# A first block with its own order of work, whole-image filters in it, and a gate stage with two batches in one list of jobs

**Profiler page.** The page is one execution under the profiler, slowest core; times in us unless marked ns, Lnnn a source line. Parts: engine busy times, 40 slices in busy tenths (PEclk is TensorE's granted clock), DMA queues, the critical chain, the costliest instruction groups (busy, mean ns, idle before and its releaser), DMA issues. The chain is left out here.

```text
span 9991.7 us, 112363 instructions
## 1 busy us (share of the span) xinstructions
PE 3961.1 (40%) x43340; PEld 2769.1 (28%) x43340; DVE 5742.4 (57%) x6835; ACT 1417.6 (14%) x2586; POOL 4491.6 (45%) x4748
## 2 busy tenths in 40 slices
PE   5014000015024015014042000265645666999996
PEld 3002000002013003012022000143424453788884
DVE  5378855588855688856666555434333332555554
ACT  1010000000001000001010000112112111444441
POOL 0177777777767777767777777400000000000000
PEclk6556555555555555555555555556676665999998
DMA  2634473434473434473433333220061113222225
GB/s 35 111 111 127 118 179 111 121 111 125 120 176 108 125 111 124 118 175 108 123 109 114 112 111 112 68 44 0 28 190 26 25 25 122 61 67 67 66 66 163
DMA packets 964001, 1001.35 MB, mean 100 GB/s; under 512 B 415958, under 2 KB 793596, under 8 KB 961788
## 3 DMA queue, kind: packets, MB, share of 16 engines
q0 software_dynamic: 221184, 604.27, 20.7%
q1 hardware_dynamic: 698156, 350.61, 14.8%
q10 hardware_dynamic: 44240, 40.35, 1.5%
HBM read 797.85 MB, written 190.61 MB: 99 GB/s over the span
## 5 line engine op out<-in xcount | busy, mean ns | idle before, releaser
L442 POOL DMA_INDIRECT l_rec<-records,l_row x4608 | 4435.4, 963 | 1941.9 <-issue 1396.4
L578 PE MATMUL l_pso<-l_id,l_att_t 128*128 128x128 f32 x128 | 60.8, 475 | 4639.2 <-DVE l_att_t L891 4639.2
L876 DVE TENSOR_TENSOR l_rec<-l_rec,l_psv 128x4608 f32<-128x4608 f32 x128 | 634.1, 4954 | 1374.1 <-DMA l_rec<-records,l_row 1371.0
L578 PEld LDWEIGHTS l_pso<-l_id,l_att_t 128*128 128x128 f32 x128 | 23.3, 182 | 4684.3 <-DVE l_att_t L891 4684.3
L891 DVE TENSOR_REDUCE l_att_t<-l_rec 128x128 f32<-128x4608 f32 x128 | 1004.2, 7845 | 4.4
L2071 DVE COPY l3p_mix<-l3p_ps 128x512 f32<-128x512 f32 x1024 | 659.8, 686 | 575.2 <-PE l3p_ps L1947 575.2
L2033 ACT ACTIVATE l3p_mix<-l3p_ps 128x512 f32<-128x512 f32 x1024 | 556.7, 596 | 661.2 <-PE l3p_ps L1947 661.2
L889 DVE TENSOR_TENSOR l_rec<-l_rec,l_psv 128x4608 f32<-128x4608 f32 x128 | 634.0, 4953 | 4.4
L877 DVE TENSOR_REDUCE l_dots<-l_rec 128x144 f32<-128x4608 f32 x128 | 633.9, 4953 | 4.4
L1947 PE MATMUL l3p_ps<-l3p_psi,l3p_ms 32*128 32x128 f32 x16384 | 611.1, 283 | 20.2 <-DVE l3p_mix L2071 16.6
L1897 POOL MEMSET l3p_xs<- 128x4096 f32 x1 | 3.5, 3511 | 1266.3 <-POOLq L55 1266.3
(11 more groups left out here) (347 smaller groups left out, 7342.2 us busy)
## 6 DMA issues: line engine op xcount, KB each, us to landing
l_rec<-records,l_row POOLq DMA_INDIRECT x4608
records<-l_area SPq DMA_DIRECT2D x128, 512.0 KB, 10.1
l2b_w<-l_w SPq DMA_DIRECT2D x32, 1024.0 KB, 12.1
l_row<-meta SPq DMA_DIRECT2D x128, 154.0 KB, 2.7
l_area<-x SPq DMA_DIRECT2D x16, 1024.0 KB, 11.4
l_x_hat<-l3t_xout ACTq DMA_DIRECT2D x4, 4096.0 KB, 16.1
l3p_xin<-l_x_hat SPq DMA_DIRECT2D x128, 128.0 KB, 3.1
l_y_raw<-l3p_yr SPq DMA_DIRECT2D x64, 256.0 KB, 3.5
```

Source lines behind the costliest of these rows:

```text
L442: pool.indirect_dma_start(out=rec[s % 2][:, k, :], out_offset=None, in_=records[b].rearrange("o g y x c d -> (o g y x) (c d)"), in_offset= ...
L578: pe.transpose(ps_a, att_t[:, :], id_s[:, :]).then_inc(s_att, 1)
L876: step(dve.tensor_tensor(keys, keys, asked.broadcast_to([P, GROUPS, TAPS * CORNERS, HC]), ALU.mult))
```

**Timings so far.**

| what | us |
|---|---|
| median of 3 runs (lowest, highest) | 9996.0 (9992.55, 10000.22) |
| the profiled execution, by its own time | 9993.42 |
| its span in the profile | 9991.7 |
| first gather (start) | 453.36 |
| attention with gathers, 453 to 6408: GpSimd busy in 4608 gathers | 4435.45 |
| the same: idle before gathers, put down to issue / to VectorE's sums (21 times) | 1396.4 / 84.4 |
| gate stage, 6632 to 7222: length | 590.00 |
| the same: TensorE / VectorE / ScalarE busy | 357.90 / 237.04 / 101.31 |
| granted TensorE clock, whole span | 0.626 |

**Computes.**

```python
# layer 0, per batch: group norm, then
qkv = x @ w_qkv + b_qkv
qkv = conv2d(qkv, w_dw, padding=1, groups=3 * c) + b_dw        # 3x3, one filter per channel
mask = sigmoid(conv1x1(pconv(q_img, pconv_mask_w), w_mask, b_mask))
off = conv1x1(pconv(q_img, pconv_off_w[i]), w_off[i], b_off[i])  # per group i of 4
k, v = deform_sample(k_img, off, mask), deform_sample(v_img, off, mask)  # 9 points, 4 corners each
out = softmax(q . k) . v @ w_proj + b_proj

# layer 2, first half, on t = tokens (4 x 4096 x 128)
n = layernorm(t)
q, k, v = n @ Wq + bq, n @ Wk + bk, n @ Wv + bv
t = t + q * sum(k * v, axis=1)                  # one vector of 128 per batch
n = layernorm(t)
probs = softmax(n @ gate_w.T + gate_b, axis=1)  # over the 4096 tokens, for each of 64 experts
vals, idx = top_k(probs, 8)
pooled = einsum(gathered tokens of idx, vals)
```

**Patch.** Batch 0 of `points` has its own list of TensorE's jobs: keys and values are turned before the offset products (in the other batches, after the points). Its three images are filtered one after the other on all 4096 columns in SBUF; its values' image and its turned keys and values lie in the gather buffers, and its records are stored before its indexes and weights. For the other batches the 32 stores of records are cut into four parts in different gaps. In layer 1 some small operands move to PSUM. In the gate stage, one list of jobs holds all four batches, with two sets of buffers; the loop over pairs and its counted waits go. The bias of the mixed values is one product of 512 columns per bank, ahead of four products, in place of one of 128 columns for each of the four.

```diff
+        v_img0 = rec[1][:, :, :].rearrange("p k d -> p (k d)")[:, 0:N]
+        kv_t0 = rec[0][:, :, :].rearrange("p k d -> p (k d)")[:, 0:2 * N].rearrange("p (t g a d) -> p t g a d", g=GROUPS, a=2, d=HC)
...
+        beside = opening + [("offs", g, 9 + g // 4) for g in range(NG)]
+        beside += [("kt", g, 14) for g in range(NG)] + [("vt", g, 17) for g in range(NG)]
+        alone = opening + [("kt", g, 9) for g in range(NG)] + [("vt", g, 10) for g in range(NG)] + [("offs", g, 11) for g in range(NG)]
...
+                if b == 0:
+                    sp.wait_ge(a_act, PA)
+                    for part in range(4):
+                        keep(b, part)
                 sp.wait_ge(a_meta, b + 1)
                 sp.dma_start(meta[b:b + 1, :, :, 0:GT].rearrange("o t p m -> (o p) t m"), index).then_inc(a_mst, 16)
...
+            def keep(b, part):
+                half, dy = part // 2, part % 2
+                kept = kv_t if b else kv_t0
+                for dx in range(2):
+                    for g in range(GROUPS):
...
-                for _ in range(10):
+                for gap in range(10):
+                    if b + 2 < BATCH and gap < 3:
+                        keep(b + 2, gap + 1)
                     yield
...
+            def filtered_whole(f, dst):
+                to = dst.rearrange("p (a b) -> p a b", b=W)
+                for t in range(TAPS):
+                    win = pads[f][:, t // 3:t // 3 + H, t % 3:t % 3 + W]
+                    if t == 0:
+                        step_a(dve.tensor_scalar(to, win, wd_s[:, f, 0:1], bd_s[:, f:f + 1], ALU.mult, ALU.add))
+                    else:
+                        step_a(dve.scalar_tensor_tensor(to, win, wd_s[:, f, t:t + 1], to, ALU.mult, ALU.add))
...
+                if b == 0:
+                    for f in range(3):
+                        filtered_whole(f, img[f])
+                        if f == 0:
+                            step_a(dve.memset(pads[0][2 * HC:3 * HC, 1:1 + H, W - 1], 0.0))
+                        dve.sem_inc(a_dw, 1)
...
+        jobs = first(0) + mixed(0) + first(1) + gated(0) + mixed(1) + first(2) + gated(1) + mixed(2)
+        jobs += first(3) + turned(0) + gated(2) + mixed(3) + gated(3) + turned(1)
...
-                        for t in range(4):
-                            i = 4 * g + t
-                            pe.matmul(bank[:, t * P:t * P + P], chan[:, i * P:i * P + P], wkv[:, :], start=True, stop=False)
-                            last = pe.matmul(bank[:, t * P:t * P + P], ones[:, :], brow[:, :], start=False, stop=True)
+                    pe.matmul(bank[:, :], ones[:, :], brow[:, :, :].rearrange("p t c -> p (t c)"), start=True, stop=False)
+                    for t in range(4):
+                        i = 4 * g + t
+                        last = pe.matmul(bank[:, t * P:t * P + P], chan[b % 2][:, i * P:i * P + P], wkv[:, :], start=False, stop=t == 3)
...
+            one(0)
+            values(0)
+            folded(0)
+            one(1)
+            added(0)
+            two(0)
+            values(1)
+            one(2)
+            folded(1)
+            added(1)
+            two(1)
+            values(2)
+            one(3)
+            folded(2)
+            added(2)
+            chosen(0)
+            values(3)
+            summed(0)
+            two(2)
+            folded(3)
+            added(3)
+            two(3)
+            chosen(1)
+            summed(1)
```

More of the change, by code:

```diff
@@ L283, in first_layers, with plan, taken, after @@
         PG, LG = 19, 11
[L284 to L295, removed]
+        opening = [("x", g, 0) for g in range(NG)]
+        opening += [("qkv", (f, g), 1) for f in range(3) for g in range(NG)]
+        opening += [("qt", g, 6) for g in range(NG)]
+        opening += [(kind, g, 7 + g // 4) for g in range(NG) for kind in ("off4", "offm")]
+        beside = opening + [("offs", g, 9 + g // 4) for g in range(NG)]
+        beside += [("kt", g, 14) for g in range(NG)] + [("vt", g, 17) for g in range(NG)]
+        alone = opening + [("kt", g, 9) for g in range(NG)] + [("vt", g, 10) for g in range(NG)] + [("offs", g, 11) for g in range(NG)]
+        PJ, PA = len(beside), len(beside) - NG
+        def plan(b):
+            return alone if b == 0 else beside
+        def taken(jobs, n):
+            return sum(1 for j in jobs[:n] if j[0] != "offs")
+        def after(jobs, kind):
+            return max(n for n, j in enumerate(jobs) if j[0] == kind) + 1
         lj = [("x", g, 0) for g in range(NG)] + [("k", g, 1) for g in range(NG)]
@@ L345, in points @@
                     yield
-                sp.wait_ge(a_act, b * PA + p_act[p_end("qt")])
+                sp.wait_ge(a_act, b * PA + taken(plan(b), after(plan(b), "qt")))
                 sp.dma_start(meta[b:b + 1, :, :, QUERY:META].rearrange("o t p m -> (o p) t m"), qry).then_inc(a_qst, 16)
@@ L355, in points @@
                 sp.wait_ge(a_act, (b + 1) * PA)
[L356 to L363, removed]
-                yield
+                keep(b, 0)
+                yield
+                if b == 1:
+                    for part in range(1, 4):
+                        keep(b, part)
+                        yield
+            def keep(b, part):
[3 more added lines that the diff above has]
+                    for g in range(GROUPS):
+                        y0 = 1 - dy + half
+                        dst = records[b][:, g, y0:y0 + H - 1:2, 1 - dx:1 - dx + W, 2 * dy + dx, :].rearrange("o t x d -> (o x) t d")
+                        src = kept[W * half:W * half + W, :, g, :, :].rearrange("p t a d -> p t (a d)")
+                        sp.dma_start(dst, src).then_inc(a_rec, 16)
             def linear(b):
@@ L504, in points @@
                         if kind == "offs":
-                            pe.wait_ge(a_act, done_act + p_act[p_end("offm")])
+                            pe.wait_ge(a_act, done_act + taken(pj, after(pj, "offm")))
                             for t in range(4):
@@ L588, in points @@
             def points(b):
+                pj = plan(b)
                 for gap in range(PG):
@@ L612, in points @@
                         if kind in ("kt", "vt"):
-                            if at == 0 and kind == "kt":
+                            if at == 0 and kind == "kt" and b:
                                 act.wait_ge(a_mst, b * 32 + 32)
-                            ins = act.activation(kv_t[:, 4 * at:4 * at + 4, :, int(kind == "vt"), :],
+                            ins = act.activation((kv_t if b else kv_t0)[:, 4 * at:4 * at + 4, :, int(kind == "vt"), :],
                                                  bank[:, :].rearrange("p (t g d) -> p t g d", g=GROUPS, d=HC), ACT.Copy)
@@ L720, in window, with filtered @@
                 return pads[f][:, 8 * g + t // 3:8 * g + t // 3 + 8, t % 3:t % 3 + W]
-            def filtered(b, f, g, dst):
+            def filtered_whole(f, dst):
[6 more added lines that the diff above has]
+                        step_a(dve.scalar_tensor_tensor(to, win, wd_s[:, f, t:t + 1], to, ALU.mult, ALU.add))
+            def filtered(f, g, dst):
                 acc = ps_c[:, :].rearrange("p (a b) -> p a b", b=W)
@@ L730, in points @@
             def points(b):
-                img = (q_img, k_img, v_img)
+                pj = plan(b)
+                img = (q_img, k_img, v_img if b else v_img0)
                 yield
@@ L743, in points @@
                 yield
-                dve.wait_ge(a_act, b * PA + p_act[p_end("qkv")])
-                for g in range(NG):
-                    filtered(b, 0, g, img[0])
+                dve.wait_ge(a_act, b * PA + taken(plan(b), after(plan(b), "qkv")))
+                if b == 0:
+                    for f in range(3):
[3 more added lines that the diff above has]
+                        dve.sem_inc(a_dw, 1)
+                for g in range(NG if b else 0):
+                    filtered(f=0, g=g, dst=img[0])
                     if g == NG - 1:
@@ L751, in points @@
                         yield
-                for g in range(NG):
-                    filtered(b, 1, g, img[1])
+                for g in range(NG if b else 0):
+                    filtered(f=1, g=g, dst=img[1])
                     if g == NG - 1:
@@ L759, in shifts @@
                 def shifts(g):
-                    n = p_end("offs") - NG + g
+                    n = after(pj, "offs") - NG + g
                     dve.wait_ge(a_job, b * PJ + n + 1)
@@ L801, in points @@
                 yield
-                for g in range(NG):
-                    filtered(b, 2, g, img[2])
+                for g in range(NG if b else 0):
+                    filtered(f=2, g=g, dst=img[2])
                     if g == NG - 1:
@@ L855, in linear @@
                 yield
-                step_l(dve.tensor_tensor(fin, fin, ls_s.unsqueeze(1).broadcast_to([P, NT, C]), ALU.mult))
+                step_l(dve.tensor_copy(ls_p, ls_s))
```

(214 more changed lines are left out.)

50 lines of the change are left out of this document (7 added, 43 removed).

**Predicted.** GpSimd's gather issue pace was taken to bound the attention, a one-batch-at-a-time chain the gate stage. Gains add: 9996 - 140 (first block) - 110 (gate stage) - 10 (stores in parts) = 9736 us, range 9650 to 9815.

**Outcome.** The kernel now needs 3.5% less time.

The changed kernel took 9643.6 us (median of 4 runs, 9631.9 to 9654.57), the kernel before 9994.3 us beside it: a ratio of 0.9648, 95% interval 0.9631 to 0.9665.

What follows compares the result with a forecast made beforehand.

Steps and rivals of the forecast that it cites:

- First block: Start to first gather: early filtering and turning let stores start near 180 to 190 us; first gather 140 us earlier.
- Gate stage: Stage of 590 us, one batch at a time: two batches in work leave mixed products as limit; 480 us, 110 less.
- The bias: Gate stage's mixed products: one bias product per bank replaces four of a group that cost 101.1 us; about 35 us less.
- Storing records in parts: Gathers of the attention: storing records in parts may take some of 84 us of gather stalls; 10 us less.
- The way to end slower: Stores spread over more tiles slow 4608 gathers from 1.25 to 1.32 us each, giving back 320 us; chance of slower 0.03.

**Why the prediction had the way right and the size wrong.**

Forecast were 9736 us, in a range of 9650 to 9815; measured were 9643.6. The 350.7 us come from no single cause. By undoing one part at a time: the stores of records no longer stand ahead of the layer-1 loads (60 us), small layer-1 operands lie in PSUM and no longer in SBUF (32 us; these are the two on-chip memories), whole-image filters (50 us) and the rest of the new order in the first block (84 us, by difference), one bias product a bank (44 to 48 us) and the single list of the gate stage (77 us, by difference). The first two parts make most of the miss: 10 us had been forecast for them together, and they brought 92.

- First block, forecast 140 us, measured 134. The steps held: with the third image filtered early the stores start at 188 us (forecast 180 to 190) and hide the offsets and points. A whole image takes 38.5 us (forecast at most 43, from a step on 1152 columns); with groups of 512 columns put back the first gather came at 369.3 in place of 319.4 us. The first gather came a little later than the forecast 305 to 315 because indexes and weights are stored behind the records: they were issued by 303 us and took 14.0 us more to land, so the rows that need them were asked for only at 317.
- Gate stage, forecast 110 us, measured 124.5. That two batches overlap and that the mixed products set the pace held: with four bias products a bank put back TensorE was busy 49 us longer and the stage grew by 48. The bias was mis-sized: 35 us were forecast. The forecast counted the bias products alone; but a bank went from 5.79 to 4.01 us because the products that are left also became shorter (see the last section).
- The step that failed: "Storing records in parts may take some of the 84 us of gather stalls: 10 us". The stretch of the gathers lost 90.5 us, 60.5 of them such stalls. The 84 us stood in the table as 21 waits for VectorE's sums, and the forecast took a small part of the total without following one of them. The longest was 27.5 us, two such made up 54 of the 84, and following one of them back would have led off VectorE: VectorE waited for ScalarE's exponent (41.1 us), ScalarE for TensorE's layer-1 transposes (65.5 us), TensorE for the layer-1 loads (62.9 us), and the loads stood in the sync engine's queue behind 124.9 us of stores. With the stores put back ahead of the loads the kernel took 9705.4 us; with the same burst behind the loads 9643.6, as with the split. So the split pays by the order it gives, not by spreading the transfers.
- A term that wasn't in the sum at all: the move of small layer-1 operands to PSUM. In the kernel before, twelve gathers had each waited out a VectorE step of 4.4 us that reads both its operands from SBUF, and nine of the twelve no longer do; with the operands back in SBUF the kernel took 9675.9 us, 32.3 us more. The mean gather of 963 ns in the row before held this unseen: 4560 gathers of 947 ns in the mean, and 48 longer ones, twelve of them of 4.2 to 5.0 us.
- The way to end slower, gathers slowed from 1.25 to 1.32 us by stores spread over more tiles, didn't happen: beside the four groups of stores in batch 1's tiles the changed kernel's gathers start every 1.25 to 1.27 us in the mean, and the mean of all gathers fell to 955 ns.

**What to carry to other kernels.**

Follow the longest wait of a total back to its first cause before pricing it: here the engine named was itself waiting, and the cause was an order in a DMA queue four steps away. A load that others wait for belongs ahead of a long run of stores in the same queue; here, once it was, the stores could stay in one burst. Where GpSimd's gathers set the pace, every VectorE step that runs beside them with both operands in SBUF is worth a look (39 us of such longer gathers are left in this kernel), and so is each small term of a change, even one that leaves the step's own time as it was.

**What the runs showed of the hardware.**

Two GpSimd gathers that began during a VectorE step on two SBUF operands lasted 4.27 and 5.03 us in place of 0.95, and ended 0.8 us after the step; with one operand in PSUM the step took the same 4.42 us and the gathers 0.95. The Trainium skill, page "SBUF — State Buffer", section "SBUF: two separate sides", says that VectorE and GpSimd share a pair of ports which one of them holds for a whole instruction, and names VectorE steps with two SBUF inputs beside a GpSimd instruction that reads SBUF. The gathers take their indexes from SBUF, and the trace agrees: they were held until the step had ended.

Products of 128 rows took longer in turns with products of one row than among themselves. TensorE in the mixed products, timeline of the kernel before (granted clock 0.50 in that stretch, 1.2 GHz):

```profile
6816.01 0.80 PE L1036 MATMUL l2a_ps<-l2a_wkv,l2a_chan 128*128 128x128 f32 x2
6816.73 0.79 PE L1037 MATMUL l2a_ps<-l2a_brow,l2a_ones 1*128 1x128 f32 x2
6817.45 0.80 PE L1036 MATMUL l2a_ps<-l2a_wkv,l2a_chan 128*128 128x128 f32 x2
```

and of the changed kernel, at the same granted clock of 0.50:

```profile
6552.67 2.07 PE L1085 MATMUL l2a_ps<-l2a_brow,l2a_ones 1*128 1x512 f32 x2
6554.67 2.08 PE L1088 MATMUL l2a_ps<-l2a_wkv,l2a_chan 128*128 128x128 f32 x8
6556.67 2.07 PE L1085 MATMUL l2a_ps<-l2a_brow,l2a_ones 1*128 1x512 f32 x2
```

A product is two instructions here. In turns with the bias, products start every 0.72 us; four in a row take 2.00 us, 0.50 each. The bias of a bank went from 2.9 to 2.0 us, and the four other products from 2.9 to 2.0 us as well. Why alternating costs this was not tried.
